# Probabilities transposed by DMA instead of by TensorE, a key weight loaded in column halves, and the second stage's first loads issued during attention

## The chip, the cores and the metric

The kernel runs on all 8 cores of one Trainium2 chip. Each core takes 4 of the 32 sequences and works alone: the same program runs on each with other inputs, and no core talks to another. The metric is the device time of the slowest core, in microseconds (us). A core has TensorE (PE; its weight loads are shown as PEld), VectorE (DVE), ScalarE (ACT), GpSimd (POOL) and SyncE (SP). SP, ACT and POOL issue DMAs; each of these engines takes its instructions in the order of the program, so that an instruction that waits holds up all behind it.

## The reference

For every sequence of 2048 tokens with 1024 features, one layer with normalisation after each part:

```python
Q, K, V = x @ Wq, x @ Wk, x @ Wv
w = einsum('bte,bse->bts', Q, K) / 32          # causal mask, softmax over s
x = layernorm(x + softmax(w) @ V)
xq = act_quant(x)                              # per token, 255 levels
h = xq @ weight_quant(w1).T                    # ternary weights, 4096 hidden
h = silu(depthwise_conv(h, 3 taps) + conv_b)
x = layernorm(x + act_quant(h) @ weight_quant(w2).T)
```

## The kernel before

**Head.** Q and K are never formed apart: with M = Wq Wk^T the scores are x M x^T. SP loads the query and key weights as 8 row blocks of 512 KB each, in turn (L287, L290), DVE casts the query blocks (L729), ACT the key blocks (L1047), and TensorE builds M in 16 units of 8 matmuls (`m_part`, L536), unit n in PSUM bank n % 8. A unit sums over all 8 row blocks and a bank holds 512 columns, so units 0 to 7 (rows 0 to 511 of M, both column halves) grow while the blocks arrive, and units 8 to 15 follow when the last block is in. ACT evicts all units. POOL issues the first load of the transposed input, XT, and the value weight Wv when ACT has cast 7 key blocks (L406, L413). Then come 8 units for the first 512 queries (`q_unit`, L529).

**Attention**, 64 steps t, one for each tile of 128 queries (4 sequences, i = t % 16 in each). On TensorE a step is `scores(t)` (L592, into banks 0 to 3), then the filler units of the step through the ring of banks 6 and 7, then `values(t-1)` (L623, into banks 4 and 5). Filler units are the value projections of tile t (V, two units), two units of the next 512 queries (Q), and the transposes of the probabilities of tile t-1 (T, `p_transposes`, L608: one 128x128 block at a time against an identity). A tile has i + 1 blocks, so up to 8 blocks make one T unit and the rest a second one: 544 blocks in 96 units. ACT evicts every ring unit in order (L972; L986 for T, into PT), and a unit may start when the unit two before it has been evicted. DVE masks the scores and takes their maximum (L770 to L774), ACT takes the exponential into Pb (L1064); `scores(t+1)` waits for it. After `values(t)` DVE makes x + attention (`attention_out`, L787 and after), POOL the normalisation's numbers, ACT applies them (`x_norm`, L995), DVE quantizes (`token_quant`, L801 to L809) and SP stores the result (L316). Beside this the second stage's weights, 32 pieces of 1 MB, come twice through two stage buffers (L311): once for ACT to sum their magnitudes (L958), and once for DVE to make them ternary (L756 to L762), which are then stored (L298). In a step SP issues, in this order, the residual rows (xres, L323), the store of a finished piece and the load of the next where there are such, and the store of tile t-2. The first weight piece is issued when the second XT load has landed.

**Between the stages.** SP waits until it has stored tile 62, then issues the transposing loads XQ of units 0 and 1 (512 tokens each, L349), the transposing load xq0 of 16 rows for the very first token (L367), and the first 8 pairs of w1 (L339). TensorE first makes a row of scales (sx, L649), then F1.

**Second stage.** 256 pairs (16 token units times 16 pairs of hidden blocks), written as steps n: F1(n) on TensorE (L672, 16 matmuls, preceded in unit 0 by 16 one-column matmuls for the first token, L664), then `pair_out` (DVE, L839), taps (ACT L1104, DVE L892), silu and magnitude (ACT), running maximum (DVE L905). F2 of pair n-24 (L693) runs in the same step, so the first 24 steps have no F2 work. In unit 0 `first_token` (DVE, L825) and then POOL's `fill` (L442) pass the first token on.

## Time and profile before

| what | value |
|---|---|
| runs shown: lowest, median, highest | 2891.37, 3220.61, 3421.32 us |
| the profiled execution | 2892.56 us, span of its slowest core 2891.0 us |
| spans of the 8 cores in it | 2886.0 to 2891.0 us, mean granted clock 0.988 to 0.990 |
| PE busy | 2794.0 us, 97% |
| DVE, ACT, POOL busy | 79%, 58%, 18% |
| chain of waits, by engine | PE 88%, DVE 5%, issue 3%, DMA 1%, ACT 1% |

The profiled execution stands beside the lowest of the three runs. Times in the trace count from the start of the span. The head lasts to about 69 us, attention from there to 1004 us, the second stage from 1026 us to the end.

### The profile page before, as it was taken

Reading aid. Unit: us, or ns where it says so; the run is one execution under the profiler, and the core shown is the slowest. Engines: PE = TensorE matmul, PEld = TensorE weight load, DVE = VectorE, ACT = ScalarE, POOL = GpSimd, SP = SyncE. Lnnn points to the kernel's source line nnn. Section 1 sums busy time; section 2 is a strip of 40 time slices with the busy share of each in tenths; the row PEclk is TensorE's granted clock in tenths of the full one; section 3 lists DMA queues with packets and bytes.
Section 4 is the critical chain, followed back from the end, with each engine's and each line's share of the span. In section 5 each row is a group of like instructions: output and inputs, shape, how many; then the busy total and the mean of one; then the engine's idle time right before and its main releaser. Section 6 shows DMA issues by size and latency. Waiting matters only on the chain.

```text
span 2891.0 us, 45902 instructions; the slowest of 8 cores (2886.0 to 2891.0 us)
## 1 busy us (share of the span) xinstructions
PE 2794.0 (97%) x13745; PEld 1303.5 (45%) x13745; DVE 2276.2 (79%) x2913; ACT 1666.2 (58%) x2331; POOL 533.3 (18%) x1049
## 2 busy tenths in 40 slices
PE   7999999999999977999999999999999999999997
PEld 2444444444444433444444444444444444444443
DVE  0554666686687779998988989989989989989880
ACT  3554554433343356566666667666766666666653
POOL 0100100010000001122222223222223222222221
PEclk9999999999999988999999999999999999999999
DMA  9854667565454343366466565556556555655546
GB/s 211 246 181 140 214 212 222 171 217 171 127 186 171 124 111 88 106 167 172 139 175 172 142 166 164 155 155 174 157 156 156 160 168 148 169 169 145 146 140 181
DMA packets 256788, 475.14 MB, mean 164 GB/s; under 512 B 86160, under 2 KB 102800, under 8 KB 248224
## 3 DMA queue, kind: packets, MB, share of 16 engines
q1 hardware_dynamic: 212112, 352.65, 39.3%
q0 software_dynamic: 26000, 52.43, 11.5%
q10 hardware_dynamic: 18432, 67.12, 6.0%
q8 instruction: 114, 1.87, 0.3%
q14 instruction: 130, 1.06, 0.1%
HBM read 381.91 MB, written 92.28 MB: 164 GB/s over the span
## 4 chain that ended last, share of the span: by engine, by line
PE 88%; DVE 5%; issue 3%; DMA 1%; ACT 1%; SPq 1%; POOL 0%; DVEq 0%; ACTq 0%; POOLq 0%
PE ps L693 29%; PE ps L672 27%; PE ps L592 8%; PE ps L623 8%; PE ps L529 7%; PE ps L520 7%; DVE H L892 2%; DVE hs L839 1%; PE ps L608 1%; DMA wst<-wk 1%; DVE HQ L872 1%; PE ps L536 1%; SPq L349 0%; PE ps L705 0%; DVE small L801 0%
## 5 line engine op out<-in xcount | busy, mean ns | idle before, releaser
L672 PE MATMUL ps<-XQ,w1r 128*128 128x512 bf16 x4096 | 936.0, 382 | 8.3 <-DVE hs L839 8.1
L693 PE MATMUL ps<-w2r,HQ 128*128 128x512 fp8e4 x4096 | 923.9, 379 | 3.8 <-ACT ob L1013 3.5
L892 DVE SCALAR_TENSOR_TENSOR H<-hs,convw,H 128x512 f32<-128x512 f32 (+1 forms) x1024 | 699.0, 744 | 0.9 <-ACT H L1104 0.3
L672 PEld LDWEIGHTS ps<-XQ,w1r 128*128 128x128 fp8e4 x4096 | 401.8, 98 | 494.0 <-issue 25.5
L693 PEld LDWEIGHTS ps<-w2r,HQ 128*128 128x128 bf16 x4096 | 401.0, 98 | 482.6 <-issue 7.7
L1127 ACT ACTIVATE H<-H,convb 128x512 f32<-128x512 f32 x512 | 340.4, 712 | 341.9 <-DVE H L892 341.5
L839 DVE TENSOR_TENSOR hs<-ps,sxb 128x1024 f32<-128x1024 f32 x256 | 311.9, 1218 | 114.7 <-PE ps L672 112.0
L1104 ACT ACTIVATE H<-hs,convw 128x512 f32<-128x512 f32 x512 | 338.8, 709 | 66.7 <-DVE hs L839 31.2
L445 POOL COPY hs<-carry 128x4 f32<-128x4 f32 x192 | 171.3, 892 | 957.8 <-DVE H L892 957.8
L905 DVE TENSOR_TENSOR macc<-macc,abuf 128x1024 f32<-128x1024 f32 x240 | 292.1, 1217 | 4.9 <-ACT abuf L1137 4.8
L872 DVE TENSOR_TENSOR HQ<-H,sqb 128x2048 int16<-128x2048 f32 x128 | 291.9, 2280 | 2.9 <-ACT sqb L1091 2.8
L986 ACT COPY PT<-ps 128x1024 bf16<-128x1024 bf16 (+4 forms) x96 | 73.3, 764 | 359.9 <-PE ps L608 359.9
L1137 ACT ACTIVATE abuf<-H 128x1024 f32<-128x1024 f32 x240 | 253.7, 1057 | 34.6 <-ACT H L1127 0.6
L592 PE MATMUL ps<-XT,QT 128*128 128x512 bf16 (+3 forms) x1280 | 245.8, 347 | 0.8 <-ACT QT L972 0.8
L623 PE MATMUL ps<-V,PT 128*128 128x512 bf16 x1088 | 245.3, 379 | 1.1 <-DVE x2b L787 1.1
L529 PE MATMUL ps<-XT,M 128*128 128x512 bf16 x1024 | 232.2, 379 | 4.1 <-ACT V L972 2.7
L520 PE MATMUL ps<-Wv,XT 128*128 128x512 bf16 x1024 | 231.8, 379 | 0.3 <-ACT PT L986 0.2
L592 PEld LDWEIGHTS ps<-XT,QT 128*128 128x128 bf16 x1280 | 120.6, 98 | 122.1 <-issue 1.3
L421 POOL TENSOR_SCALAR small<-small 128x1 f32<-128x1 f32 x64 | 14.5, 227 | 869.0 <-DVE small L794 869.0
L801 DVE TENSOR_REDUCE small<-x2b 128x1 f32<-128x1024 f32 x64 | 78.1, 1220 | 115.2 <-ACT x2b L995 115.2
L787 DVE SCALAR_TENSOR_TENSOR x2b<-ps,small,xres 128x1024 f32<-128x1024 f32 x64 | 82.2, 1284 | 104.8 <-PE ps L623 104.0
L623 PEld LDWEIGHTS ps<-V,PT 128*128 128x128 bf16 x1088 | 105.1, 98 | 122.5 <-issue 2.0
(89 smaller groups left out, 2116.9 us busy)
## 6 DMA issues: line engine op xcount, KB each, us to landing
w2r<-w2q_s SPq DMA_DIRECT2D x512, 256.0 KB, 3.1
w1r<-w1q_s SPq DMA_DIRECT2D x256, 256.0 KB, 2.7
xres<-x SPq DMA_DIRECT2D x64, 512.0 KB, 4.3
stage<-w1t SPq DMA_DIRECT2D x32, 1024.0 KB, 7.1
x_s<-x2b ACTq DMA_DIRECT2D x64, 512.0 KB, 3.8
stage<-w2t SPq DMA_DIRECT2D x32, 1024.0 KB, 6.5
ob<-x_s POOLq DMA_DIRECT2D x64, 512.0 KB, 7.9
y<-ob ACTq DMA_DIRECT2D x64, 512.0 KB, 3.6
```

The costliest lines, as they stand in the source:

```text
L520: mm = e.matmul(bank(b), XT[s % 2][:, cd * T + i * 128:cd * T + (i + 1) * 128], Wv[:, cd * D + h * 512:cd * D + (h + 1) * 512], start=(cd ...
L529: mm = e.matmul(bank(b), M[:, cd * D + ce * 128:cd * D + (ce + 1) * 128], XT[s % 2][:, cd * T + sb * 512:cd * T + (sb + 1) * 512], start=( ...
L592: mm = e.matmul(ps[:, kb * 512:kb * 512 + n], QT[t // 4 % 2][:, ce * 512 + iq * 128:ce * 512 + (iq + 1) * 128], XT[s % 2][:, ce * T + kb * ...
L623: mm = e.matmul(bank(4 + h), PT[t % 2][:, c * 128:(c + 1) * 128], V[:, c * D + h * 512:c * D + (h + 1) * 512], start=(c == 0), stop=(c == i))
L672: mm = e.matmul(bank(2 * half + c), w1r[k % 8][:, cd * 256 + c * 128:cd * 256 + (c + 1) * 128], XQ[u % 2][:, cd * 512:(cd + 1) * 512], sta ...
L693: mm = e.matmul(bank(4 + 2 * q + h), HQ[:, c * 512 + tok:c * 512 + tok + 128], wc[:, h * 512:(h + 1) * 512], start=(c == 0), stop=(c == NH ...
L839: e.tensor_tensor(hv[:, :, 2:514], bank(2 * half, 2).rearrange("p (c k) -> p c k", k=512), sxb[u % 2][:, :].unsqueeze(1).to_broadcast([128 ...
L872: e.tensor_tensor(hi.rearrange("p (c k) -> p c k", k=512), h4, sqb[:, :].unsqueeze(1).to_broadcast([128, 4, 512]), OP.mult).then_inc(S["vQ ...
L892: e.scalar_tensor_tensor(o[:, 0:m], hv[:, c * 514 + k:c * 514 + k + m], convw[:, 3 * ch + k:3 * ch + k + 1], o[:, 0:m], OP.mult, OP.add).t ...
L905: e.tensor_tensor(macc[:, :], macc[:, :], abuf[P % 2][:, :], OP.max).then_inc(S["vM"], 1)
L1104: e.activation(hslot(q), hv[:, c * 514:c * 514 + 512], AF.Copy, scale=convw[:, 3 * ch:3 * ch + 1]).then_inc(S["aTap"], 1)
L1127: e.activation(o, o, AF.Silu, bias=convb[:, ch:ch + 1]).then_inc(S["aSilu"], 1)
```

## The change

- The query and key weights come in 16 loads of 512 KB through 8 buffers, in the order of `HEAD_LOADS`; the key weight is laid out so that a load holds two row blocks of one column half. M is built half by half: all 8 rows of the left half in 8 banks, then the right half. DVE and ACT share the evictions. POOL issues the first XT load after 5 key casts instead of 7.
- The T units, the identity and ACT's copies into PT are gone. SP issues one or two transposing DMAs for each tile, from Pb to PT, as soon as ACT has written Pb. The exponential of tile t waits for the DMAs of tile t-2, which read the same buffer.
- Steps 0 to 3 are laid out anew: V units of tiles 0 to 3 in steps 0 and 1, the Q units in steps 2 and 3.
- XQ of units 0 and 1, xq0 and the first 7 pairs of w1 are issued in steps 50 to 52. `values(63)` moves behind F1(0), and DVE's `attention_out(63)` and `token_quant(63)`, ACT's `x_norm(63)` and the store of tile 63 into the second stage's first steps. `first_token` moves from DVE to ACT.

```diff
 def slot_order(t):
-    first = [("T", t - 1, g) for g in range(groups((t - 1) % NT))] if 1 <= t <= NTT else []
     v = [("V", t, h) for h in range(2)] if t < NTT else []
     q = [("Q", t // 4 + 1, 2 * (t % 4) + k) for k in range(2)] if t // 4 + 1 < NTT // 4 else []
-    fill = q if t % NT == 0 and t else v + q
-    before = first[0:1] + fill + first[1:2]
-    return before, (v if t % NT == 0 and t else [])
+    if t % NT == 0 and t:
+        return q, v
+    if t < 4:
+        return [[("V", 2 * t + k, h) for k in range(2) for h in range(2)],
+                [("Q", 1, 4 * (t - 2) + k) for k in range(4)]][t // 2], []
+    return v + q, []
...
+HEAD_LOADS = [("q", 0), ("k", 0), ("q", 1), ("q", 2), ("k", 1), ("q", 3), ("q", 4), ("k", 2), ("q", 5),
+              ("q", 6), ("k", 3), ("q", 7), ("k", 4), ("k", 5), ("k", 6), ("k", 7)]
...
+    def transposed(t, g):
+        n = sum(1 for k in range(t % 2, t + 1, 2) if groups(k % NT) > g)
+        return DS[f"pt{g}"][t % 2], 16 * n
...
         @block.sync
+            for n, (kind, k) in enumerate(HEAD_LOADS):
+                if n >= 8:
+                    w.wait_ge(*head_cast(n - 8))
+                e.dma_start(wst[n % 8][:, :], (d_wq if kind == "q" else d_wk)[:, k * D:(k + 1) * D]
+                            ).then_inc(slot("wh", n)[0], 16)
...
+            def transpose_p(t):
+                i = t % NT
+                w.wait_ge(S["aS"], t + 1)
+                if t >= 2:
+                    w.wait_ge(S["pA"], t - 1)
+                for g in range(groups(i)):
+                    n = min(8, i + 1 - 8 * g)
+                    e.dma_start_transpose(
+                        PT[t % 2][:, 1024 * g:1024 * g + 128 * n].rearrange("p (c k) -> p c k", k=128),
+                        Pb[t % 2][:, 1024 * g:1024 * g + 128 * n]
+                    ).then_inc(DS[f"pt{g}"][t % 2], 16)
...
                 for _u in slot_pieces(t):
                     next_piece += 1
                     load_piece(next_piece)
+                transpose_p(t)
                 if t >= 2:
                     store_xq(t - 2)
+                if t == 3 * NT + 2:
+                    load_xq(0)
+                elif t == 3 * NT + 3:
+                    e.dma_start_transpose(xq0[:, :].rearrange("p (c t) -> p c t", t=16),
+                                          d_xq[0:16, :]).then_inc(DS["xq0"][0], 16)
+                    load_xq(1)
+                elif t == 3 * NT + 4:
+                    for n in range(7):
+                        load_w1(n)
...
-                if n == 1:
+                if n == 4:
                     store_xq(NTT - 1)
...
         @block.gpsimd
-            w.wait_ge(S["aCast"], ND - 1)
+            w.wait_ge(S["aCast"], 5)
             load_xt(0, 0)
...
         @block.tensor
+            for jh in range(2):
+                for ce in range(ND):
+                    w.wait_ge(S["vCast"], ce + 1)
+                    w.wait_ge(S["aCast"], 4 * jh + ce // 2 + 1)
+                    for i in range(ND):
+                        if jh and ce == 0:
+                            w.wait_ge(*evicted(("M", 0, i)))
+                        mm = m_part(jh, i, ce)
...
             def values(t):
-                w.wait_ge(*evicted(("T", t, 0)))
+                w.wait_ge(*transposed(t, 0))
...
                     if c == 8:
-                        w.wait_ge(*evicted(("T", t, 1)))
+                        w.wait_ge(*transposed(t, 1))
...
                 fillers(before)
+                if t == NTT:
+                    break
                 if t >= 1:
                     values(t - 1)
                 fillers(behind)
             for what, k in steps_b():
+                if what == "F1" and k == 1:
+                    values(NTT - 1)
...
         @block.vector
                 if t >= 1:
                     attention_out(t - 1)
+                if t == NTT - 1:
+                    unit_scales(0)
...
-            unit_scales(0)
             for n in range(STEPS):
-                if n < NP:
-                    first_token(n)
                 if n < NPAIR:
                     pair_out(n)
                 if n == 0:
+                    attention_out(NTT - 1)
+                if n == 1:
                     token_quant(NTT - 1)
...
         @block.scalar
-                early = 2
+                early = 1
...
                     w.wait_ge(S["vS"], 3 * t + 3)
+                    if t >= 2:
+                        w.wait_ge(*transposed(t - 2, 0))
+                        if groups((t - 2) % NT) > 1:
+                            w.wait_ge(*transposed(t - 2, 1))
...
+            def first_token(P):
+                w.wait_ge(S["pC0"], P + 1)
+                w.wait_ge(S["aSx0"], 1)
+                w.wait_ge(S["gInit"], 5)
+                e.activation(carry[:, :].rearrange("p (c k) -> p c k", k=2)
+                             [:, 2 * P:2 * P + 2, 1], bank(6 + P % 2)[:, 0:2], AF.Copy, scale=sx0
+                             ).then_inc(S["aC0"], 1)
             token_scales(0)
+            first_token(0)
             for n in range(STEPS + 2):
+                if n + 1 < NP:
+                    first_token(n + 1)
```

TensorE at the end of attention and the start of the second stage, before: the last two steps, the scales (L649), the first pairs.

```order
L592 MATMUL ps<-XT_57,QT_62 128x512 x32
L608 MATMUL ps<-identB,Pb_73 128x128 x8
L520 MATMUL ps<-Wv,XT_57 128x512 x16
L608 MATMUL ps<-identB,Pb_73 128x128 x7
L623 MATMUL ps<-V,PT_75 128x512 x30
L608 MATMUL ps<-identB,Pb_74 128x128 x16
L623 MATMUL ps<-V,PT_76 128x512 x32
L649 MATMUL ps<-identF,small 128x128 x5
L664 MATMUL ps<-xq_102,w1r_86 128x1 x16
L672 MATMUL ps<-XQ_84,w1r_86 128x512 x16
L664 MATMUL ps<-xq_102,w1r_87 128x1 x16
```

The same place in the changed kernel, where L628 are the scores, L562 the V units, L646 the values, L676 the scales, L691 and L699 F1.

```order
L628 MATMUL ps<-XT_57,QT_62 128x512 x32
L562 MATMUL ps<-Wv,XT_57 128x512 x16
L646 MATMUL ps<-V,PT_79 128x512 x30
L676 MATMUL ps<-identF,small 128x128 x5
L691 MATMUL ps<-xq_106,w1r_90 128x1 x16
L699 MATMUL ps<-XQ_88,w1r_90 128x512 x16
L646 MATMUL ps<-V,PT_80 128x512 x32
L691 MATMUL ps<-xq_106,w1r_91 128x1 x16
```

The transposes are gone, and the last 32 matmuls of the values stand behind the first pair.

SP in the last steps, before: a step is a residual load, the store of a ternary piece, the next piece's load, and the store of a quantized tile.

```order
L323 DMA xres_77<-x 128x1024 [waits vL]
L298 DMA w2q_s<-tern_72 128x2048 [waits vTern]
L311 DMA stage_66<-w2t 128x2048
L316 DMA xq_s<-xq_82 128x1024 [waits vU]
L323 DMA xres_78<-x 128x1024 [waits vL]
```

The same step in the changed kernel.

```order
L380 DMA xres_81<-x 128x1024 [waits vL]
L317 DMA w2q_s<-tern_76 128x2048 [waits vTern]
L330 DMA stage_66<-w2t 128x2048
L371 DMA_TRANSPOSE PT_79<-Pb_77 128x8x128 [waits aS,pA]
L371 DMA_TRANSPOSE PT_79<-Pb_77 128x7x128
L335 DMA xq_s<-xq_86 128x1024 [waits vU]
L380 DMA xres_82<-x 128x1024 [waits vL]
```

Two transposing DMAs stand between the piece's load and the store of the tile; the first waits for the exponential (aS) and for the values that read the buffer before (pA).

ACT in the first step of attention in the changed kernel, where L997 is the eviction of a V unit, L1083 the exponential and L981 the magnitudes of a weight piece.

```order
L997 CAST V<-ps 128x512 [waits pRing] x2
L1083 ACTIVATE Pb_77,small<-ps,small 128x128 [waits vS]
L997 CAST V<-ps 128x512 [waits pRing] x2
L981 ACTIVATE stage_65,psums<-stage_65 128x2048 [waits d_pl0]
L997 CAST V<-ps 128x512 [waits pRing] x2
```

The evictions of the second step's units stand behind the magnitudes, and these behind the landing of the first weight piece.

## Rows read from the trace of the kernel before

**Rows 1.** Stretches: length, busy per engine (instructions), granted clock, DMA share, GB/s.

```profile
764.00:995.00 231.00, 229.51 (x1216) 111.08 (x1215) 170.65 (x265) 87.69 (x131) 16.93 (x48) 1.00 0.44 156
995.00:1026.00 31.00, 10.01 (x70) 5.37 (x69) 9.72 (x18) 4.94 (x6) 2.12 (x6) 0.71 0.63 134
1026.00:1160.00 134.00, 107.99 (x661) 48.74 (x659) 121.06 (x165) 83.47 (x115) 13.31 (x47) 0.90 0.28 86
1160.00:2740.00 1580.00, 1577.03 (x7395) 726.33 (x7393) 1464.39 (x1668) 1067.71 (x1484) 406.57 (x724) 1.00 0.57 158
```

**Rows 2.** L608 over the whole run: duration ns min/median/max, first and last start.

```profile
L608 PE MATMUL ps<-identB,Pb x544: 219/219/220, 77.1 to 996.0; 128*128 128x128 bf16 x182
```

**Rows 3.** Timeline, last attention steps: start, length, engine, line, operation [idle before <- releaser].

```profile
971.86 1.87 ACT L1064 ACTIVATE Pb<-ps,small 128x1920 bf16<-128x1920 f32 x1
...
974.93 0.34 SPq L316 DMA_DIRECT2D xq_s<-xq  x1
...
977.50 7.07 PE L592 MATMUL ps<-XT,QT 128*128 128x512 bf16 x32
...
980.04 0.33 SPq L323 DMA_DIRECT2D xres<-x  x1
...
988.72 6.64 PE L623 MATMUL ps<-V,PT 128*128 128x512 bf16 x30
...
995.19 1.06 PE L608 MATMUL ps<-identB,Pb 128*128 128x128 bf16 x16
```

**Rows 4.** L349, transposing loads of 1 MB: ns on SP's queue min/median/max, then landing.

```profile
L349 SPq DMA_TRANSPOSE XQ<-xq_s x16: 3990/6428/7675, 1006.3 to 2570.0; - x16
...
DMA to landing us min/median/max: 6.1/9.2/10.4
```

**Rows 5.** Timeline, SP: the transposing load of 16 rows of 1024.

```profile
1014.02 1.21 SPq L367 DMA_TRANSPOSE xq<-xq_s  x1
```

**Rows 6.** Timeline, from the last values to the first pair.

```profile
995.88 1.28 DVE L787 SCALAR_TENSOR_TENSOR x2b<-ps,small,xres 128x1024 f32<-128x1024 f32 x1
...
1000.49 1.24 ACT L995 ACTIVATE x2b<-x2b,small 128x1024 f32<-128x1024 f32 x1 [2.62 <-POOL small L427]
...
1008.49 1.30 PE L649 MATMUL ps<-identF,small 128*128 128x128 f32 x5 [4.11 <-DVE small L817]
...
1032.55 1.22 DVE L839 TENSOR_TENSOR hs<-ps,sxb 128x1024 f32<-128x1024 f32 x1 [5.92 <-PE ps L672]
```

**Rows 7.** Timeline of DVE in the first pairs of the second stage.

```profile
1037.04 1.22 DVE L839 TENSOR_TENSOR hs<-ps,sxb 128x1024 f32<-128x1024 f32 x1
...
1041.08 1.23 DVE L839 TENSOR_TENSOR hs<-ps,sxb 128x1024 f32<-128x1024 f32 x1
...
1065.18 0.21 DVE L825 TENSOR_SCALAR carry<-ps,small 128x2 f32<-128x2 f32 x1
```

**Rows 8.** Timeline of the head and of attention's first steps.

```profile
26.43 1.05 ACT L1047 CAST WkS<-wst 128x1024 bf16<-128x1024 f32 x1 [1.46 <-DMA wst<-wk]
...
28.77 0.69 DVE L729 CAST WqS<-wst 128x1024 bf16<-128x1024 f32 x1 [2.88 <-DMA wst<-wq]
...
33.19 20.01 PE L536 MATMUL ps<-WkS,WqS 128*128 128x512 bf16 x80 [3.67 <-ACT WkS L1047]
...
33.69 1.12 POOL L406 DMA_DIRECT2D XT<-xt  x1 [32.41 <-ACT WkS L1047]
...
64.90 0.86 SPq L311 DMA_DIRECT2D stage<-w1t  x2
...
68.92 0.61 PE L592 MATMUL ps<-XT,QT 128*128 128x128 bf16 x8 [0.82 <-ACT QT L972]
...
77.01 1.91 ACT L958 ACTIVATE stage<-stage 128x2048 f32<-128x2048 f32 x1
```

**Rows 9.** L406, XT loads issued up to 120 us: landing.

```profile
DMA to landing us min/median/max: 12.1/29.5/51.9
```

**Rows 10.** L311, the first two weight pieces, issued at 64.9 and 65.3 us: landing.

```profile
DMA to landing us min/median/max: 10.7/11.9/13.2
```

More of the change, by code:

```diff
@@ L91 @@
 PIECE = {u: n for n, u in enumerate(PIECES)}
-HEAD_UNITS = [("M", n) for n in range(2 * ND)] + [("Q", 0, ce) for ce in range(ND)]
+HEAD_UNITS = [("M", jh, i) for jh in range(2) for i in range(ND)] + [("Q", 0, ce) for ce in range(ND)]
+HEAD_LOADS = [("q", 0), ("k", 0), ("q", 1), ("q", 2), ("k", 1), ("q", 3), ("q", 4), ("k", 2), ("q", 5),
+              ("q", 6), ("k", 3), ("q", 7), ("k", 4), ("k", 5), ("k", 6), ("k", 7)]
 def steps_b():
@@ L210, in build_program @@
     stage = [at(f"stage{k}", [128, 2048], F32, oE + 8192 * k) for k in range(2)]
-    wst = [at(f"wst{k}", [128, 2 * D], F32, oH + 49152 + 8192 * k) for k in range(4)]
+    wst = [at(f"wst{k}", [128, D], F32, oH + 49152 + 4096 * k) for k in range(8)]
     tern = [at(f"tern{k}", [128, 2048], F8, oE + 16384 + 2048 * k) for k in range(2)]
@@ L262, in evicted, with head_cast @@
         if u in HEAD:
-            return S["aHead"], HEAD[u] + 1
+            n = HEAD[u]
+            return S["vHead" if n % 2 else "aHead"], n // 2 + 1
         return S["aRing"], RA[u] + 1
+    def head_cast(n):
+        kind, k = HEAD_LOADS[n]
+        return S["vCast" if kind == "q" else "aCast"], k + 1
     def ring_free(u):
@@ L317, in store_xq, with load_w1, load_xq @@
                             ).then_inc(slot("xqo", t)[0], 16)
+            def load_w1(P):
+                if P < 8:
+                    w.wait_ge(S["pA"], 3 * NT)
+                    w.wait_ge(*slot("pst", P // 2 * 2))
+                    w.wait_ge(*slot("pst", P // 2 * 2 + 1))
+                else:
+                    w.wait_ge(S["pF1"], P - 7)
+                e.dma_start(w1r[P % 8][:, :], d_w1q[P % NP]).then_inc(slot("w1", P)[0], 16)
+            def load_xq(u):
+                if u == LASTU:
+                    w.wait_ge(DS["xqz"][0], 16)
+                for t in range(4 * u + 3, min(4 * u + 5, NTT)):
+                    w.wait_ge(*slot("xqo", t))
+                if u >= 2:
+                    w.wait_ge(S["pF1"], NP * (u - 1))
+                else:
+                    w.wait_ge(S["pA"], 3 * NT)
+                e.dma_start_transpose(XQ[u % 2][:, :].rearrange("p (c t) -> p c t", t=512),
+                                      d_xq[512 * u + 1:512 * u + 513, :]
+                                      ).then_inc(slot("xqi", u)[0], 16)
+            def transpose_p(t):
[9 more added lines that the diff above has]
+                    ).then_inc(DS[f"pt{g}"][t % 2], 16)
             next_piece = 0
@@ L726, in _ @@
             w.wait_ge(S["vInit"], 1)
-            for n in range(ND):
-                w.wait_ge(*slot("wq", n))
-                e.tensor_copy(WqS[:, n * D:(n + 1) * D], wst[n % 4][:, 0:D]
-                              ).then_inc(S["vCast"], 1)
-            for n in range(2, 5):
+            for n, (kind, k) in enumerate(HEAD_LOADS):
+                if kind == "q":
+                    w.wait_ge(*slot("wh", n))
+                    e.tensor_copy(WqS[:, k * D:(k + 1) * D], wst[n % 8][:, :]).then_inc(S["vCast"], 1)
+            for n, u in enumerate(HEAD_UNITS):
+                if n % 2:
+                    w.wait_ge(S["pHead"], n + 1)
+                    e.tensor_copy(head_place(u), bank(n % 8)).then_inc(S["vHead"], 1)
+            for n in range(1, 4):
                 w.wait_ge(DS["c"][n], 16)
@@ L1107, in _ @@
                 if n == 0:
+                    x_norm(NTT - 1)
+                if n == 1:
                     x_store(NTT - 1)
@@ L1175 @@
     wk = rows(np.asarray(L0_attn_Wk).T, D)
+    wk = np.ascontiguousarray(
+        wk.reshape(128, ND, 2, 512).transpose(0, 2, 1, 3).reshape(128, -1))
     wv = rows(L0_attn_Wv, D)
```

185 lines of the change are left out of this document (59 added, 126 removed).

## The prediction

> **What bounds the kernel now.** I read the stretches first. In the last sequence of attention TensorE is busy for 229.5 of 231 us at granted clock 1.00, and so it is in the three sequences before; in the second stage from 1160 us on it is busy for 1577 of 1580 us. Between them stand two stretches in which it is not: 995 to 1026 us with 10.0 us busy in 31, and 1026 to 1160 us with 108 in 134, where DVE has 121 [rows 1]. So work taken off TensorE counts in full in attention, nothing counts in the steady second stage that does not touch TensorE, and the two other stretches go by the chain of waits. The head is bounded by its loads, as its part below shows.
>
> **The transposes on TensorE.** There are 544 of them, of 219 ns each by their records [rows 2], but they are pipelined: 16 in a row take 1.06 us [rows 3], so one more costs (1.06 - 0.22) / 15 = 56 ns. 544 times that is 30.5 us; the upper bound, 1.06 / 16 for each, is 36. The last 31 belong to the passage below, so 513 blocks or **28.7 us** go here. ACT's copies go too, but nothing in attention waits for ACT long enough to count. Of the price on TensorE the Trainium skill, "VectorE: DVE Perf Modes", section "The three transpose paths", says 390 ns for a 128x128 block; 544 times that would be 212 us of gain, and the row of 56 ns speaks against it.
>
> **The transposing DMAs in their place.** The trace has none from SBUF to SBUF, so I bound the price by its transposing loads from memory. 1 MB, as much as 32 blocks, takes SP's queue 3.99 us at best and 7.7 at worst, and lands after 6.1 to 10.4 us [rows 4]: 0.125 us for a block. 16 rows of 1024, as much as one block, take 1.21 us [rows 5]. Low bound: 0.125 us for each block; high bound: 1.21. I take a fixed part with a slope between the two, (3.99 - 1.21) / 31 = 0.09 us: a DMA of 8 blocks takes 1.21 + 7 x 0.09 = 1.8 us of SP, a late tile's pair 3.7, and lands 2.1 us after (6.1 - 3.99), so 5.8 us after the exponential; a DMA of many blocks is nearer to the 1 MB load than to the single one. How long may it take? The exponential of tile 62 ends at 973.7 us and its values start at 988.7 [rows 3], 15.0 us, of which 0.84 are transposes that go: 14 us remain, and with Q units more. So it is hidden. On SP the DMAs stand ahead of the store of tile t-2 and of the next residual load. Between these two SP has nothing to do from 975.3 to 980.0 us [rows 3], 4.7 us, and 3.7 fit. If they did not, the next residual load would be late, for which DVE waits only a step later. Cost 0, up to the bounds that the rivals work out.
>
> **From attention to the second stage.** Before, TensorE stands still for most of the 21 us without work there [rows 1], since SP issued XQ and w1 only after the store of tile 62. Now they are there. What is late next is the row of scales: its input stands on DVE behind `attention_out(62)`. I count from the end of the last scores (977.50 + 7.07 = 984.6 us). DVE reaches L787 at +11.3, since ternary work stands ahead of it [rows 6], and has the scales' input 3.1 us later, +14.4: from L787 to ACT's L995 are 4.6 us [rows 6], of which I put, as an estimate, 1.7 to POOL's three instructions and 2.9 to DVE, and 0.2 to the scales' own instruction. TensorE has been done with `values(62)` since about +10 and waits. The scales take 1.3 us, F1(0) 3.9 (16 matmuls at 0.216, the pace of the 30 in 6.6 us of [rows 3], and the first token's), so +19.7; `values(63)`, now behind it, 32 matmuls or 6.9 us, +26.6; F1(1) +30.5. The second `pair_out` comes then, instead of at 1037.0 us, which is +52.4 [rows 7]. But the tail of tile 63 now lies in the second stage's steps, and two queues hold it up: POOL's `fill(0)` stands behind its numbers for tile 63, which wait for `attention_out(63)` (+29.6) and take 1.7 us; ACT's first tap waits for `fill(0)`, and `x_norm(63)` stands behind that tap. So: POOL's numbers at +31.3, the fill and two taps 1.6, `x_norm` 1.24 [rows 6], `token_quant` 3.3 (1037.04 - 1032.55 less the 1.22 of `pair_out` [rows 6, 7]), the first taps on DVE 2.8 (1041.08 - 1037.04 less 1.22), and a tenth or two at each hand-over: the third `pair_out` starts at about +41. Before it started at 1041.1 us, +56.5 [rows 7]. Gain 15.5 us. DVE bounds the pairs after that, and loses 14 times 0.13 to 0.21 us of `first_token` [rows 7], 2 us. ACT, which takes it, has 50 us to spare there [rows 1]. Sum **17 us**; bounds 11 (each of the two queues costs a pair's 3 us more) and 25 (the whole shift of the second `pair_out`, plus first tokens).
>
> **The head.** M's left half needs 12 loads instead of 16. The 12th landed at 26.4 us, the 13th at 28.8, and the last made TensorE start its 80 final matmuls at 33.2; they took 20.0 us to 53.2, 2.7 more than 80 x 0.216 [rows 8], with the clock at half for a part. Now the 12th is cast at 27.1, its 8 matmuls end at about 29, and the 64 of the right half fill the arrival of the last four loads: 29 + 13.8 + 2 = 45 us. The first Q unit also needs XT. POOL issues it after the fifth key cast, 28.8 + 1.0 = 29.8 us instead of 33.7, and it landed after 12.1 us [rows 8, 9]; that is 41.9 us, up to 45 since three weight loads still run. So about 44 instead of some 54, and **10 us** earlier first scores, at 58.9 instead of 68.9 us [rows 8]; bounds 7 and 11.5.
>
> **The opening of attention.** This is where a stall goes to. The second XT load lets SP issue the first weight piece, before at 64.9 us [rows 8]; now at about 61, since those loads are bound by bandwidth and move by 3.9 us, not by 10. The piece lands after 10.7 us [rows 10], now at 71.7; ACT's magnitudes of step 0 wait for it, take 1.9 us [rows 8], and in step 1 ACT has evictions behind them. TensorE reaches the third unit of step 1 at 58.9 + 0.6 + 6.9 + 1.0 + 3.4 = 70.8 us; that unit waits for the eviction of the first, at 74.2. Cost **4 us**; bounds 0 and 8 (the first transposing DMAs queue behind two pieces of 1 MB and may make `values` wait as well). Later steps have the room shown above.
>
> **The sum.** 28.7 + 17 + 10 - 4 = 51.7 us off the profiled execution's 2892.6 us: **2841 us**, 1.8% less. That execution stands 0.04% above the lowest of the three runs shown and 10% under their median of 3220.6; the forecast is for an execution like it. What a measurement of this kernel can tell from no change is about 2%, or 58 us: the forecast lies just inside it, and a faster one begins at 2835 us.
>
> **The rivals.**
>
> *The opening and the passage cost less.* If nothing in step 1 waits and the passage gives 25 us: 28.7 + 25 + 11 = 65, 2828 us. For it: all the waits I put in have bounds of zero. Against: the queues that make them are in the program's order. Chance 0.14.
>
> *The transposes land late in the last steps.* At the high bound, 1.21 us for a block, a tile of 16 blocks takes SP 19.4 us and its second DMA lands 21.5 us after the exponential. Its blocks are needed 14 + 3.4 = 17.5 us after it in the last four steps, which have no Q units, and some 24 us after it elsewhere: 4 x 4 = 16 us lost, 2857 us; with waits behind the pieces of 1 MB, and DVE short of time in the steps with ternary work, up to 2890. For it: the 1.21 us row, and loads of 1 MB that took 7.7 us of queue [rows 4, 5]. Chance 0.18. The section of the Trainium skill named above has a rule against this change: transpose by TensorE where the result may go to PSUM; a DMA takes 1309 ns for a block. By that figure a late tile would take 21 us, the loss would be about 22 us and the time 2863. No run shown here has such a DMA from SBUF.
>
> *SP becomes the bound, and the kernel slower.* If a transposing DMA out of SBUF costs 2 us for a block, step i of a sequence takes SP 2 (i + 1) + 1.1 us, the latter for the other issues. TensorE's step takes 7.0 + 0.86 i (fillers 6.9 us, scores and values 0.43 us for a block each, [rows 3]). From i = 4 on SP is longer, over a sequence by 83 us less some 8 of slack; four sequences: 300 us, so 3140. It decides from about 1.6 us: there the excess is 27 us for a sequence, 108 in all, and 2949 us is slower by 2%. Against: 1.6 is above both rows. For: the source differs from any in the trace. Chance 0.12. This also covers that the exponential waits for the DMAs of two tiles before.
>
> **The numbers.** Forecast 0.56, rivals 0.14, 0.18, 0.12. Predicted 2841 us. The range runs from 2818 (upper bound of the transposes, 36, in the fast case) to 2892 us and leaves the slow case and little else out. Faster by over 2%: 0.13 from the first rival, and a fourth of the forecast's 0.56: 0.27. Slower: 0.12. Within 2%: 0.61.
>
> **What would show it.** Attention without the transposes' line, with TensorE busy as before and no wait of the values for a DMA after the first steps; about 15 us without work on TensorE around step 63 and F1(0) shrunk to 4; first scores near 59 us; a wait of V units for ACT in step 1. SP's transposing DMAs near 1.8 us for 8 blocks. If they take 10 us or more, the forecast is wrong, and the values' waits say by how much.

## The result, and the profile after

The changed kernel took 2955.38 us in the median of its five executions (2849.74 to 3242.62 us), the kernel before 3220.61 us (2891.37 to 3421.32). In three executions of each, one half of the chip's cores ran at a lower granted clock than the other, and that, not the kernel, sets these two medians; everything below compares the other executions (of e8's trace, cores 4 to 7). There the ratio is **0.986 (95% interval 0.984 to 0.988)**: 1.4% faster, inside the 2% that the prediction took for no change. The profiled execution went from 2892.56 to 2852.13 us, 40.4 us less where 51.7 were forecast; its slowest core from 2891.0 to 2850.5 us.

The page's first lines, for the slowest core: busy time, share, instructions; then the chain of waits by engine.

```profile
PE 2762.7 (97%) x13201; PEld 1273.1 (45%) x13201; DVE 2282.0 (80%) x2909; ACT 1592.6 (56%) x2239; POOL 539.6 (19%) x1050
...
PE 80%; DVE 8%; issue 5%; ACT 2%; DMA 2%; POOL 1%; SPq 1%; DVEq 0%; ACTq 0%; POOLq 0%
```

TensorE has 31.3 us less work than before, and still 97% of the span. The same stretches as in [rows 1]:

```profile
764.00:995.00 231.00, 224.29 (x1116) 104.98 (x1115) 171.62 (x264) 70.29 (x107) 18.48 (x54) 0.99 0.67 195
995.00:1026.00 31.00, 26.60 (x196) 12.43 (x193) 29.86 (x40) 23.06 (x38) 4.86 (x12) 0.89 0.27 78
1026.00:1160.00 134.00, 107.17 (x570) 48.44 (x570) 129.25 (x153) 84.54 (x124) 23.16 (x44) 0.95 0.32 90
1160.00:2740.00 1580.00, 1578.84 (x7399) 726.62 (x7398) 1462.96 (x1667) 1073.44 (x1491) 409.41 (x731) 1.00 0.57 158
```

The hole from 995 to 1026 us is filled (26.6 us busy instead of 10.0), and the steady second stage is as it was. Where the 40 us come from is read best by splitting the span at four instructions: DVE's addition of the residual for tile 3 and for tile 62 (L787 before, L818 now), and the third and the 31st `pair_out`. All numbers are worked out from the traces of the eight cores.

| part of the span | forecast | slowest core of each | mean of 8 cores |
|---|---|---|---|
| start to tile 3 (head 10, opening -4, 10 blocks) | -6.6 | 115.8 to 110.8: -5.0 | -3.2 |
| tile 3 to tile 62 (518 blocks at 56 ns) | -29.0 | 880.0 to 861.1: **-18.9** | -23.2 |
| tile 62 to the third `pair_out` (the rest of the 15.5) | -14.1 | 45.2 to 29.8: -15.4 | -13.8 |
| third to 31st `pair_out` (first tokens) | -2.0 | 166.4 to 163.2: -3.3 | -2.0 |
| to the end | 0 | +2.1 | +0.1 |
| sum | -51.7 | -40.5 | -42.1 |

In the kernel before, the second part was 880.0 to 880.1 us on all eight cores. Now it runs from 854.9 to 861.1, so something in attention waits that differs from core to core. The transposing DMAs, which take the place of [rows 2] (line, number, ns on SP's queue min/median/max; then from issue to landing; core 1):

```profile
L371 SPq DMA_TRANSPOSE PT<-Pb x96: 1112/1334/5553, 69.9 to 968.6; - x96
...
DMA to landing us min/median/max: 2.3/4.8/13.4
```

One TensorE wait for them is recorded on this core, at the seam between the second and the third sequence; the other seven cores wait 0.7 to 1.3 us at this place. The timeline around it (start, length, engine, line; `x2` are two issues with what lies between them):

```profile
501.72 11.44 SPq L330 DMA_DIRECT2D stage<-w1t  x2
...
507.30 1.97 ACT L1083 ACTIVATE Pb<-ps,small 128x2048 bf16<-128x2048 f32 x1
...
510.75 1.92 ACT L981 ACTIVATE stage<-stage 128x2048 f32<-128x2048 f32 x1
...
513.31 7.02 SPq L371 DMA_TRANSPOSE PT<-Pb  x2
...
524.12 2.13 PE L646 MATMUL ps<-V,PT 128*128 128x512 bf16 x5 [3.57 <-DMA PT<-Pb]
```

Steps 24 to 31 load two weight pieces each. SP's second load needs a buffer that ACT frees with its magnitudes (L981), and ACT does those after the exponential of the same step. So SP stands until 512.7 us, and the transposes, behind it in program order, are issued 4 us after the exponential's end, behind 2 MB of loads, and the pair takes 7.02 us of the queue. `values(31)` wait 3.57 us, and their first matmuls run at 0.43 us each instead of 0.216 [rows 3]; the granted clock from 524 to 528 us is 0.57, so most of it lies at the lower of the two levels, 1.2 GHz. Step 31 takes 15.9 us here, 11.3 to 11.9 us on the other cores.

The head, to be read against [rows 8]:

```profile
29.88 0.59 PE L577 MATMUL ps<-WkS,WqS 128*128 128x512 bf16 x2 [0.35 <-ACT M L1063]
29.90 1.12 POOL L447 DMA_DIRECT2D XT<-xt  x1 [28.58 <-ACT WkS L1056]
...
32.01 1.04 ACT L1056 CAST WkS<-wst 128x1024 bf16<-128x1024 f32 x1 [0.83 <-DMA wst<-wk]
...
33.68 1.01 PE L577 MATMUL ps<-WkS,WqS 128*128 128x512 bf16 x2 [1.76 <-ACT M L1063]
...
35.12 14.89 PE L577 MATMUL ps<-WkS,WqS 128*128 128x512 bf16 x58 [0.42 <-ACT M L1063]
...
49.85 3.40 PE L571 MATMUL ps<-XT,M 128*128 128x512 bf16 x15
...
64.77 0.61 PE L628 MATMUL ps<-XT,QT 128*128 128x128 bf16 x8 [0.94 <-DVE QT L761]
```

The right half of M starts at 29.9 us, as forecast, but two matmuls at a time until 35.1: ACT's evictions of the left half (L1063), all but the first, each stand behind a key cast (L1056) that waits for its load. The first Q unit comes at 49.9 us, not at 45, and the first scores at 64.8, not at 58.9.

The passage, against [rows 6, 7]:

```profile
971.95 1.28 DVE L818 SCALAR_TENSOR_TENSOR x2b<-ps,small,xres 128x1024 f32<-128x1024 f32 x1
...
974.78 0.18 DVE L848 TENSOR_SCALAR small<-sxa,small 128x5 f32<-128x5 f32 x1
...
975.11 1.30 PE L676 MATMUL ps<-identF,small 128*128 128x128 f32 x5 [4.09 <-DVE small L848]
...
980.91 7.07 PE L646 MATMUL ps<-V,PT 128*128 128x512 bf16 x32
981.25 1.22 DVE L861 TENSOR_TENSOR hs<-ps,sxb 128x1024 f32<-128x1024 f32 x1
...
988.23 1.28 DVE L818 SCALAR_TENSOR_TENSOR x2b<-ps,small,xres 128x1024 f32<-128x1024 f32 x1 [5.68 <-PE ps L646]
...
992.99 1.33 ACT L1135 ACTIVATE H<-hs,convw 128x512 f32<-128x512 f32 x2 [4.27 <-POOL hs L483]
...
994.23 1.22 ACT L1003 ACTIVATE x2b<-x2b,small 128x1024 f32<-128x1024 f32 x1
...
1001.76 1.22 DVE L861 TENSOR_TENSOR hs<-ps,sxb 128x1024 f32<-128x1024 f32 x1 [0.17 <-DVE H L914]
```

This goes as forecast: TensorE waits 4.09 us for the scales, ACT 4.27 us for POOL's fill, the last `x_norm` stands behind the first taps, and the third `pair_out` starts 47.7 us after the start of the last scores (63.6 before).

### The profile page after: what moved, and what is told of

It is laid out like the page before. It is cut to its first block, busy times and chain, and to the rows that moved or that the text cites. A ratio compares the mean times of both kernels' runs of the same rounds, so it can differ in the third digit from the quotient of the medians.

```text
span 2850.5 us, 44925 instructions; the slowest of 8 cores (2842.5 to 2850.5 us)
## 1 busy us (share of the span) xinstructions
PE 2762.7 (97%) x13201; PEld 1273.1 (45%) x13201; DVE 2282.0 (80%) x2909; ACT 1592.6 (56%) x2239; POOL 539.6 (19%) x1050
## 4 chain that ended last, share of the span: by engine, by line
PE 80%; DVE 8%; issue 5%; ACT 2%; DMA 2%; POOL 1%; SPq 1%; DVEq 0%; ACTq 0%; POOLq 0%
PE ps L720 27%; PE ps L699 25%; PE ps L646 7%; PE ps L628 7%; PE ps L571 6%; PE ps L562 6%; DVE H L914 2%; DVE hs L861 2%; DVE HQ L894 2%; DVE x2b L818 1%; PE ps L577 1%; DMA wst<-wk 0%; ACT H L1160 0%; DMA wst<-wq 0%; DMA stage<-w1t 0%
## 5 line engine op out<-in xcount | busy, mean ns | idle before, releaser
L699 PE MATMUL ps<-XQ,w1r 128*128 128x512 bf16 x4096 | 933.2, 381 | 8.2 <-DVE hs L861 8.0
L699 PEld LDWEIGHTS ps<-XQ,w1r 128*128 128x128 fp8e4 x4096 | 401.1, 98 | 491.7 <-issue 22.0
L997 ACT CAST V<-ps 128x512 bf16<-128x512 f32 x128 | 74.6, 583 | 454.8 <-PE ps L562 454.3
L646 PE MATMUL ps<-V,PT 128*128 128x512 bf16 x1088 | 247.0, 381 | 3.6 <-DMA PT<-Pb 3.6
L628 PE MATMUL ps<-XT,QT 128*128 128x512 bf16 (+3 forms) x1280 | 245.8, 347 | 0.9 <-DVE QT L761 0.9
L562 PE MATMUL ps<-Wv,XT 128*128 128x512 bf16 x1024 | 231.1, 379 | 0.0
L628 PEld LDWEIGHTS ps<-XT,QT 128*128 128x128 bf16 x1280 | 120.6, 98 | 122.2 <-issue 1.4
L646 PEld LDWEIGHTS ps<-V,PT 128*128 128x128 bf16 x1088 | 106.8, 98 | 133.5 <-issue 6.2
L818 DVE SCALAR_TENSOR_TENSOR x2b<-ps,small,xres 128x1024 f32<-128x1024 f32 x64 | 82.2, 1284 | 102.9 <-PE ps L646 101.6
```

Of the source, the lines that this page charges most:

```text
L562: mm = e.matmul(bank(b), XT[s % 2][:, cd * T + i * 128:cd * T + (i + 1) * 128], Wv[:, cd * D + h * 512:cd * D + (h + 1) * 512], start=(cd ...
L628: mm = e.matmul(ps[:, kb * 512:kb * 512 + n], QT[t // 4 % 2][:, ce * 512 + iq * 128:ce * 512 + (iq + 1) * 128], XT[s % 2][:, ce * T + kb * ...
L646: mm = e.matmul(bank(4 + h), PT[t % 2][:, c * 128:(c + 1) * 128], V[:, c * D + h * 512:c * D + (h + 1) * 512], start=(c == 0), stop=(c == i))
L699: mm = e.matmul(bank(2 * half + c), w1r[k % 8][:, cd * 256 + c * 128:cd * 256 + (c + 1) * 128], XQ[u % 2][:, cd * 512:(cd + 1) * 512], sta ...
```

## The experiments

My theory after the result had three parts: the transposes on TensorE cost what the row of 56 ns says, and attention gives a part of it back where SP issues the DMAs late; the head's gain is lost to ACT's order, and what more it gave would be lost in the opening; the passage is bounded by the scales and the tail of tile 63. The rivals stand in the expectations. Each kernel is timed beside the kernel before.

**e1: the transposing DMAs alone.** The kernel before, with this part of the change and nothing else:

```diff
-    first = [("T", t - 1, g) for g in range(groups((t - 1) % NT))] if 1 <= t <= NTT else []
...
-    before = first[0:1] + fill + first[1:2]
-    return before, (v if t % NT == 0 and t else [])
+    return fill, (v if t % NT == 0 and t else [])
...
                     load_piece(next_piece)
+                transpose_p(t)
```

> The kernel before with one part alone: the probabilities' transposes go by DMA, the head and the passage to the second stage stay. Theory (TensorE's slots count in full, 56 ns a block, and the DMAs are hidden except at a seam between sequences): attention's first to last scores shorten by 20 to 28 us, of which about 5 are lost where the DMAs of steps 24 to 31 stand on SP behind a weight piece; but at the end of attention the last tile's values now wait for a DMA, 2 to 4 us more; in all 2865 to 2875 us. Rival (the DMAs disturb the other transfers or engines): no shorter than 2885 us.

Measured: 2866.3 us (2865.7 to 2875.2), ratio 0.992 (0.990 to 0.993). Tile 3 to tile 62 takes 855.8 us in the mean, 24.2 less than before; the other parts differ from before by less than 1 us in the mean. No values wait for a DMA at the end of attention, where 2 to 4 us were expected. So of the gain about 25 us are the transposes, and some 15 the other parts.

**e6: the price of a transpose on TensorE.** The kernel before, each transpose done twice:

```diff
-                    mm = e.transpose(b[:, c * 128:(c + 1) * 128],
-                                     Pb[t % 2][:, k * 128:(k + 1) * 128], identB[:, :])
+                    for _twice in range(2):
+                        mm = e.transpose(b[:, c * 128:(c + 1) * 128],
+                                         Pb[t % 2][:, k * 128:(k + 1) * 128], identB[:, :])
```

> The kernel before, with each of the probability blocks transposed twice on TensorE (the second time into the same place). This prices one transpose where it stands. By the row that the forecast took, 56 ns of TensorE for each of 544 blocks in line with the matmuls: 544 x 56 ns = 30.5 us more than before, 2921 to 2924 us. If a transpose cost what the page's 390 ns say (the Trainium skill, VectorE: DVE Perf Modes, section The three transpose paths), 212 us more: 3100 us. If TensorE had time to spare there, nothing more: 2892 us.

Measured: 2920.1 us, ratio 1.008 (1.005 to 1.011), just below the first figure's 2921 to 2924. The records still show 219 ns for one (ns min/median/max):

```profile
L609 PE MATMUL ps<-identB,Pb x1088: 219/219/219, 74.8 to 1021.9; 128*128 128x128 bf16 x182
```

but tile 3 to tile 62 takes 906.7 us on every core, 26.7 more. That is 26.7 / 518 = 51.5 ns for a block: the slope of a row of pipelined matmuls is the price, not the length of a record. By it taking them away can give about 26.7 us, and 880.0 - 26.7 = 853.3 us is what the best cores of e9 and e10 reach (853.2).

**e5: the DMAs between the two pieces.** The changed kernel, with SP's order changed in steps 24 to 31:

```diff
-                for _u in slot_pieces(t):
+                for k, _u in enumerate(slot_pieces(t)):
+                    if k == 1:
+                        transpose_p(t)
                     next_piece += 1
                     load_piece(next_piece)
-                transpose_p(t)
+                if len(slot_pieces(t)) < 2:
+                    transpose_p(t)
```

> The changed kernel, but in the eight steps that issue two pieces of second-stage weights (24 to 31) SyncE issues the transposing DMAs between the two pieces instead of behind both. Theory: in those steps the second piece's load waits for ScalarE's magnitudes of the same step and keeps transpose_p(31) back by 4 us and behind 2 MB of loads, so that values(31) wait (3.6 us on core 1, 0.7 to 2.0 us on the others). Then values(31) don't wait for a DMA any more, scores(48) start 3 to 5 us earlier against scores(16) than the 467.0 us of the changed kernel, and the end is 2 to 5 us earlier: 2845 to 2848 us. Rival: the step before the second sequence's end is bound by ScalarE's magnitudes and evictions themselves (PE waits for ACT V); then the wait only changes its name and the time stays at 2850 to 2852 us.

Measured: 2848.2 us (2847.4 to 2849.4), where the changed kernel had 2849.7 and 2852.1; its slowest core 2845.6 instead of 2850.5 us. The same place on core 1:

```profile
506.95 2.58 SPq L371 DMA_TRANSPOSE PT<-Pb  x2
...
517.84 7.07 PE L649 MATMUL ps<-V,PT 128*128 128x512 bf16 x32
```

The pair is issued 0.2 us after the exponential and takes SP 2.58 us, the values wait for nothing, and step 31 takes 10.5 us on **all** eight cores. Tile 3 to tile 62 falls from 856.9 to 854.8 us in the mean. So the cause of the wait at the seam is shown. On one core it is still 858.1, from single waits elsewhere that were not taken apart.

**e7: one DMA for each block.** The changed kernel, with the loop over groups of 8 blocks replaced by one over blocks:

```diff
-                    e.dma_start_transpose(
-                        PT[t % 2][:, 1024 * g:1024 * g + 128 * n].rearrange("p (c k) -> p c k", k=128),
-                        Pb[t % 2][:, 1024 * g:1024 * g + 128 * n]
...
+                    for c in range(n):
+                        a, b = 1024 * g + 128 * c, 1024 * g + 128 * c + 128
+                        e.dma_start_transpose(
+                            PT[t % 2][:, a:b].rearrange("p (c k) -> p c k", k=128),
+                            Pb[t % 2][:, a:b]
...
```

> The changed kernel with one transposing DMA for each 128 x 128 block instead of one for up to eight: 544 DMAs on SyncE's queue instead of 96. If each takes SyncE 1.1 to 1.3 us whatever its size (the changed kernel's median is 1.33 us, its shortest 1.11), a late step takes 16 x 1.2 = 19 us of SyncE: the last block is issued about 19 us after the exponential, where about 14 us are to be had, so values wait 5 to 8 us in the last three or four steps of each sequence and less before: 60 to 120 us in all, 2910 to 2970 us. Rival: a DMA costs SyncE in proportion to its bytes (0.15 us for one block), then the time stays at 2850 to 2860 us.

Measured: 2964.2 us, ratio 1.023 (1.016 to 1.030); the first theory held, though the lower clock named below was not in it. The line of the DMAs on core 2 (ns on SP's queue, who waited, landing):

```profile
L373 SPq DMA_TRANSPOSE PT<-Pb x544: 1093/1234/3247, 70.5 to 1094.1; - x182
...
  PE ps L648: 71.1, 26
...
DMA to landing us min/median/max: 2.2/4.0/15.2
```

A DMA of one block takes 1.23 us of the queue in the median, one of up to eight 1.33: the price on the queue is for the DMA, not for its bytes. This is the world of the prediction's second rival, 1.21 us for a block, and it costs not the 16 us that the rival worked out but 112 us against the changed kernel: 71.1 us of waits of the values, about 10 more for V's evictions, and 35 us in which TensorE is busy longer with the same matmuls (2797.6 us instead of 2762.7). These 35 us go with the clock: the mean granted clock of the span is 0.978 instead of 0.990, which over 2962 and 2850 us is 37 us more lost.

**e2: ACT evicts first.** The changed kernel, with the three late key casts behind ACT's four evictions of M's left half:

```diff
-                if n in (0, 2, 4):
-                    key_cast(5 + n // 2)
+                if n == 6:
+                    for k in range(5, 8):
+                        key_cast(k)
```

> The changed kernel, in which ACT makes its last three key casts behind its four evictions of M's left half instead of between them. Theory (the head gave 4 us instead of 10 because ACT's evictions stood behind casts that wait for loads, so that the right half began two matmuls at a time and at half clock): first scores at about 61 us instead of 64.8, total 3 to 4 us less. Rival (the loads themselves are the bound): first scores where they were, within 1 us. Second rival (the forecast's stall in the opening): first scores earlier, but step 1 loses 2 us or more to the first weight piece.

Measured: ratio 0.986 (0.984 to 0.988), 2849.9 and 2851.4 us: no gain in all. On the slowest core:

```profile
30.49 14.14 PE L577 MATMUL ps<-WkS,WqS 128*128 128x512 bf16 x64 [0.20 <-ACT M L1063]
...
44.47 13.98 PE L571 MATMUL ps<-XT,M 128*128 128x512 bf16 x64
...
59.39 0.61 PE L628 MATMUL ps<-XT,QT 128*128 128x128 bf16 x8 [0.94 <-DVE QT L761]
...
62.47 0.80 SPq L330 DMA_DIRECT2D stage<-w1t  x2
...
71.57 1.91 ACT L981 ACTIVATE stage<-stage 128x2048 f32<-128x2048 f32 x1 [3.99 <-DMA stage<-w1t]
...
74.19 5.30 PE L562 MATMUL ps<-Wv,XT 128*128 128x512 bf16 x16 [2.96 <-ACT V L997]
```

This is the forecast's head to the microsecond (first Q unit 44.5, forecast 45; first scores 59.4, forecast 58.9), and behind it the forecast's stall: ACT's magnitudes wait 3.99 us for a piece issued at 62.5, V's evictions stand behind them, and TensorE waits and then takes 0.33 us for a matmul. The mean start of scores(4) is 99.1 us, against 98.6 in the changed kernel. The head alone is worth nothing here.

**e8: the magnitudes out of the way.** e2, and ACT's magnitudes of the first piece moved from step 0 to the end of step 1, with `transpose_p(1)` ahead of the third piece on SP:

```diff
...
                 for kind, m in slot_pieces(t):
-                    if kind == "A":
+                    if kind == "A" and t == 1:
+                        magnitudes(0)
+                    if kind == "A" and t > 0:
                         magnitudes(m)
```

> The changed kernel with ScalarE's three late key casts behind its four evictions of M's left half (as in the second experiment, where the first scores came 5.4 us earlier and all was lost again in step 1), and with ScalarE's magnitudes of the first weight piece moved from the end of step 0 to the end of step 1, behind that step's evictions of V; SyncE issues transpose_p(1) ahead of the third piece. Theory: the magnitudes wait 4.0 us for a load that is issued only after the second block of transposed inputs has landed, and V's evictions wait behind them; without that, scores(4) start at 94 to 96 us instead of 99.6 and the end is 4 to 5 us earlier, 2845 to 2847 us. Rival: step 1 is bound by the loads themselves or by V's evictions on ScalarE (0.59 us each, four per step, against 3.5 us of matmuls for two); then scores(4) stay at 99 us and the time at 2850 us.

Measured: 2848.4 and 2853.9 us; no difference that this can tell from the changed kernel. On cores 4 to 7 of the trace, scores(4) start at 95.6, 95.7, 98.9 and 99.6 us: two as the theory has it, two as the rival. The wait changed its name. Core 5:

```profile
62.87 0.86 SPq L330 DMA_DIRECT2D stage<-w1t  x2
64.92 1.28 SPq L371 DMA_TRANSPOSE PT<-Pb  x1
...
78.85 1.01 PE L649 MATMUL ps<-V,PT 128*128 128x512 bf16 x2 [3.81 <-DMA PT<-Pb]
```

The first transposing DMA is issued in time and lands 13.8 us later, behind 2 MB of weight pieces (10.9 to 13.8 us on cores 4 to 7). The prediction had named this, in the upper bound of the opening.

**e3: the scales early.** The changed kernel, with `unit_scales(0)` ahead of `attention_out(62)` on DVE:

```diff
+                if t == NTT - 1:
+                    unit_scales(0)
                 if t >= 1:
                     attention_out(t - 1)
-                if t == NTT - 1:
-                    unit_scales(0)
```

> The changed kernel, in which DVE makes the input of the first scales row ahead of the attention output of tile 62 instead of behind it. Theory (TensorE stands for 4.1 us waiting for it): F1(0) starts 4 us earlier, the third pair_out 3 to 4 us earlier, total 3 to 4 us less. Rival (the pairs wait for tile 63's normalisation and quantizing anyway, and this waits for tile 63's values, whose DMA or POOL's order decides): third pair_out within 1 us of where it was.

Measured: 2845.2 us (2844.1 to 2846.3), ratio 0.984 (0.982 to 0.985). Tile 62 to the third `pair_out` takes 25.3 us on all cores, against 30.6 in the mean in the changed kernel.

**e4: the values of tile 63 ahead of F1(0).** The changed kernel, with DVE's and ACT's work on tile 63 moved up likewise:

```diff
-                if t == NTT:
-                    break
                 if t >= 1:
                     values(t - 1)
...
-                if what == "F1" and k == 1:
-                    values(NTT - 1)
```

> The changed kernel, in which the values of tile 63 stand ahead of the scales and F1(0) again, with DVE's and ACT's work for tile 63 in front accordingly; the early loads stay. Theory (the early loads are the gain of the passage, and putting the values behind F1(0) costs, because tile 63's tail then holds up the first pairs): third pair_out about 33 us after the last scores instead of 40.7, total 6 to 8 us less. Rival (the values must wait for their DMA, so the move hides it): the wait for the DMA costs 3 us or more, the total is within 2 us.

Measured: 2843.4 and 2845.5 us; the same part takes 22.7 to 23.7 us, 7.3 less than in the changed kernel. So the passage gained without the values behind F1(0), and with them there it gave 7 us away. These 7 us and e3's are largely the same: ahead of the scales, the values fill TensorE's wait for them. From the start of the last scores to the third `pair_out` it takes 47.7 to 49.1 us in the changed kernel, 43.4 in e3 and 40.7 to 41.6 in e4 (on the cores whose records are complete), so only 2 to 3 us of e4's gain go beyond e3's. That these are lost to tile 63's tail on DVE, POOL and ACT between the first pairs was not tried by itself.

**e9: all but the head.** e5, e3 and e4 together, with the broadcast of the scales ahead of `values(63)` and `attention_out(62)` ahead of the last ternary work:

```diff
+                if t == NTT:
+                    sx_out(0)
                 if t >= 1:
                     values(t - 1)
```

> The changed kernel with what the experiments found, except in the head: SyncE's transposing DMAs between the two pieces of steps 24 to 31 (worth 3 us in experiment e5); the scales of the first second-stage unit computed before attention_out(62) (4.5 us in e3), their broadcast on TensorE ahead of values(63), values(63) ahead of F1(0) with the vector and scalar work of the last tile moved up likewise (7 us in e4, which included the e3 gain only in part), and attention_out(62) ahead of the last ternary piece, since e4's values(63) waited 2.36 us for it. Theory: the passage from scores(63) to the third pair_out shrinks from 47.7 us in the changed kernel to about 39, step 31 costs 10.4 us on every core, and the gains add: 2851 - 3 - 8 = 2840 us (2837 to 2843). Rival: the second stage's first vector and scalar operations take up what the passage gives, as hs14 gave back nothing before: then no earlier than e4's 2843.4.

Measured: 2842.9 us (2842.5 to 2843.2), ratio 0.983 (0.981 to 0.985), 3 us over the forecast and within 1 us of e4's faster execution: the rival. Tile 3 to tile 62 is near its best (854.0 us in the mean). But from the start of the last scores to the third `pair_out` it takes 42.5 us on the six cores whose records are complete, where e4 had 40.7 to 41.6 and the changed kernel 47.7 to 49.1. The slowest core:

```profile
968.60 7.07 PE L649 MATMUL ps<-V,PT 128*128 128x512 bf16 x32 [1.13 <-DVE x2b L834]
...
985.32 0.54 PE L707 MATMUL ps<-xq,w1r 128*128 128x1 bf16 x16 [1.94 <-ACT carry L1130]
...
992.46 1.22 DVE L877 TENSOR_TENSOR hs<-ps,sxb 128x1024 f32<-128x1024 f32 x1 [0.17 <-DVE H L930]
```

The values wait 1.13 us, 2.36 in e4, but F1(2) then waits 1.94 us for ACT's first tokens. That this wait is what takes the gain was not tried by itself.

**e10: e9 and a head without its stalls.** Beside e2's edit, the weight pieces are loaded from step 1 on, behind `transpose_p(1)`, and summed two steps later than before, with steps 10 and 15 to catch up:

```diff
+MAGS = {2: [0], 3: [1], 4: [2], 5: [3], 6: [4], 7: [5], 8: [6], 9: [7], 10: [8, 9], 11: [10],
+        12: [11], 13: [12], 14: [13], 15: [14, 15]}
+LOADS = {1: [0, 1], 11: [10, 11], 16: [16, 17]}
```

> The kernel of e9 with the head of e8 made complete: key casts behind the four evictions, and the first pieces of the second stage's weights loaded only behind transpose_p(1), each summed two steps after it would have been (with two catch-up steps at 10 and 15), so that neither the transposing DMAs of steps 0 and 1 stand behind 2 MB of weight loads (cores 5 to 7 of e8 waited 2.4 to 3.8 us for the first one) nor V's evictions behind the magnitudes. Theory: scores(4) start at 94 to 96 us on all cores, not 95.6 to 99.6, and the end is 3 to 4 us earlier than e9: 2836 to 2838 us. Rival: the transposing DMA lands late behind the loads of the transposed inputs alone, or the sums come late at the end of sequence 0: then the time is e9's, or some us more.

Measured: 2838.6 us (2837.0 to 2839.9), 0.6 over the forecast's upper end, ratio **0.981 (0.980 to 0.983)**, the fastest of all. The first transposing DMA lands 6.6 to 7.3 us after its issue on all cores. Scores(4) start at 93.0 to 95.3 us, in the mean 4.7 us before e9's (4.3 before the changed kernel's), and 4.2 us are left at the end of the span (2837.6 to 2833.4 in the mean, against e9).

## Why the prediction was right or wrong

**The number.** The step that failed for the median is "the forecast is for an execution like it": the range up to 2892 us was drawn around the profiled execution and holds none of the spread that the three runs shown of before already had; the median, 2955.4 us, lies outside it. For an execution like it, 2852.1 us lies 11 us over the forecast and inside the range.

**The transposing DMAs, "so it is hidden".** This step failed in its mechanism, and with the price below it is the largest miss, 10 us. I gave the DMAs the time from the exponential's end on, and took it that SP has then reached them. In steps 24 to 31 it has not: it stands at a load that waits for ACT's work behind the same exponential. Nor were there 14 us at the seam, "and with Q units more": scores(32) take 0.61 us, not 7.07, and from the exponential's end to the start of the values are 11.1 us in e5. I had looked at what stands behind the DMAs on SP, and not what stands ahead. e5 shows it by moving them. Of the 10.1 us that the slowest core misses between tiles 3 and 62, 5.4 are this in step 31 (the wait of 3.57 and the slower matmuls), and 2.3 the price: 51.5 ns for a block (e6), not 56. Another 2.3 lie between tiles 15 and 27, where e5 gains too (160.6 to 159.7 us in the mean) but leaves some; that part was not taken apart. The size of the DMAs was taken too high, a pair 2.58 us of SP in the e5 row instead of 3.7, which did no harm.

**The price on TensorE.** Right, to 8%. The Trainium skill, "VectorE: DVE Perf Modes", section "The three transpose paths", gives 390 ns for a block there. e6 measured 51.5, so the runs do not agree. For a DMA the same section of the Trainium skill gives 1309 ns for a block. That is near what e7's DMAs of one block took of the queue (1.23 us), not their landing (4.0 us in the median), and a DMA of up to eight blocks took about the same. The rule that the prediction quotes from that section, TensorE where the result may go to PSUM, stands on the same page of the Trainium skill under "Rules for kernel authors". Here TensorE is 97% busy, and going against that rule gave 26 us by itself (e1).

**Head and opening.** Their sum was right on the slowest core (-5.0, forecast -6.6; -3.2 in the mean), by two errors that hide each other. The head gave 4.2 us between the two slowest cores, not 10, and 2.5 in the mean of the eight (first scores at 66.2 and 63.7 us); the core that I read started last of all, at 68.9. I filled the loads' arrival with the right half's matmuls and left out that each needs a bank that ACT empties, and that ACT's queue has waiting casts in it. The stall of 4 us in the opening was not there, because the scores came later. e2 takes the first error away and finds the second, at the place and of the size forecast.

**The passage.** Right in its steps and its size: 15.8 us gained from the last scores to the third `pair_out` on the slowest core, forecast 15.5 (14.3 in the mean of the six cores whose records are complete in both); the first tokens 2.0 us in the mean, forecast 2. The 2.1 us that the table's slowest core gives back behind the 31st pair are inside the spread of the cores, 1683.3 to 1686.5 us there in the kernel before.

**The rivals.** SP did not become the bound, and a block did not cost 1.6 us. e7 makes the second rival's condition true and shows that its price was worked out much too low, 16 us where the chip took 112: the values wait 26 times, in all four sequences and not only in the last four steps of the run, and TensorE runs at a lower clock behind waits.

## What to carry to other kernels

When work moves to a queue that runs in program order, look first at what stands **ahead** of it there and for whom that waits, and only then at what stands behind: here one load that waited for ScalarE held back DMAs that had 11 us to be done in. Two steps of a forecast that depend on each other (an earlier start, the stall that it runs into) are tested together; one alone moved the time by nothing. Where one core of eight sets the time, waits that differ from core to core count by their worst, so an order that cannot be late is worth more than the mean says.

## What the runs showed of the hardware that was not expected

- A transposing DMA from SBUF to SBUF takes 1.23 us of SP's queue in the median for one block (e7) and 1.33 for up to eight (changed kernel). It lands after 2.2 us at the earliest. With two weight pieces of 1 MB ahead of it on the same queue the first one landed after 10.9 to 13.8 us (e8), and after 6.6 to 7.3 us without them (e10).
- A transpose that its record gives as 219 ns costs 51.5 ns in a row, the same when 518 of them are added (26.7 us) and when they are taken away (26.8 us on the best cores of e9 and e10).
- Short waits of TensorE cost more than their length: after 3.57 us, at 524 us, the granted clock was 0.57 for 4 us and the next matmuls took 0.43 us each. With 26 waits in e7 the same matmuls were 35 us longer busy, at a mean granted clock of 0.978 instead of 0.990.
